# Opening an adaLN block by channel halves: order of the first loads, of the first columns and of head 0

## The edit

The opening works by channel halves and no longer by token halves. The identity is loaded ahead of the first columns; these come in two transfers, ordered so that each holds shift and scale of one channel half. Of the weights of heads 0 and 1 each head has a transfer of its own, head 0's ahead of the values' and head 1's behind the rotation table. The table holds the 512 key positions only; VectorE makes the 256 query positions from it (times 1/128) after it has landed. The second columns' transfer and their reductions move behind the start of head 0's rotation. All eight turns run in one go, into one bank for each channel half, with eleven matmuls of `keep_warm` behind them (before: two between the halves and twelve behind). VectorE takes half 0 of h as soon as its two columns are reduced, ScalarE half 1. Head 0's weights are split before the values', their low part by VectorE and no longer by GpSimd, and TensorE projects head 0 before the values of block 0. One hunk is left out: it declares semaphores for the new transfers.

```diff
@@ -53,14 +53,14 @@
     STEP_TURNS += [("gu", _g, 0), ("gu", _g, 1), ("d", _g - 1, 0)]
 STEP_TURNS.append(("d", GROUPS - 1, 0))
 LATE = H - 3
-WARM_FIRST, WARM_TURN, WARM_NORM = 12, (2, 12), (1, 2, 0)
+WARM_FIRST, WARM_TURN, WARM_NORM = 12, 11, (1, 2, 0)
 LASTS = [(m, t) for t in LAST_TILES for m in (H - 2, H - 1)]
 
 
 BK_K, BK_Q, BK_V, BK_Y = 0, 1, 6, 7
 BK_S = [3, 2]
 BK_T = [5, 4]
-BK_H = [[2, 4], [3, 5]]
+BK_H = [2, 4]
 BK_ROWS = 0
 
 BK_GATE, BK_UP, BK_TURN = [0, 1], [2, 3], [4, 5]
@@ -148,7 +148,8 @@
         rot_f = ab("rot_f", [P, T + Q])
         rot_hi = ab("rot_hi", [P, 2, T + Q], F32R)
         rot_lo = ab("rot_lo", [P, 2, T + Q], F32R)
-        product = [cosx[:, q * M:(q + 1) * M] for q in range(3)] + [sinx[:, 0:M]]
+        product = [[cosx[:, q * M:(q + 1) * M] for q in range(3)] + [sinx[:, 0:M]],
+                   [xn[:, q, :] for q in range(2 * C)]]
         negmax = ab("negmax", [P, 2, QT])
         rowsum = ab("rowsum", [P, 2, QT])
         rinv = ab("rinv", [P, 2, QT])
...
@@ -366,6 +370,10 @@
                 reach(sp, wlo_qk, 2 * (pair - 1))
                 sp.dma_start(raw_qk[:, pair % 2], wqk[pair]).then_inc(ld_qk[pair % 2], 16)
 
+            def load_head(m):
+
+                sp.dma_start(raw_qk[:, 0, m], wqk[0][:, m]).then_inc(ld_head[m], 16)
+
             def load_v(g):
                 reach(sp, wlo_v, C * (g - 1))
                 sp.dma_start(raw_v[:, g % 2], wv[g]).then_inc(ld_v[g % 2], 16)
@@ -385,15 +393,17 @@
             sp.dma_start(xn[:, 0:2, :], x[:, 0:2, :]).then_inc(ld_x[0], 16)
             sp.dma_start(c_both[:, :], c_rows).then_inc(ld_c, 16)
             sp.dma_start(xn[:, 2:4, :], x[:, 2:4, :]).then_inc(ld_x[1], 16)
-            sp.dma_start(wcols_sb[:, 0], wcols[:, 0]).then_inc(ld_mod[0], 16)
             sp.dma_start(id_f[:, :], ident).then_inc(ld_id, 16)
+            for b in range(C):
+                sp.dma_start(wcols_sb[:, 0, 2 * b:2 * b + 2], wcols[:, 0, 2 * b:2 * b + 2]).then_inc(ld_mod[b], 16)
+            load_head(0)
             load_v(0)
-            load_qk(0)
-            sp.dma_start(wcols_sb[:, 1], wcols[:, 1]).then_inc(ld_mod[1], 16)
-            sp.dma_start(rope_sb[:, :, :], rope).then_inc(ld_rope, 16)
+            sp.dma_start(rope_sb[:, :, 0:T], rope).then_inc(ld_rope, 16)
+            load_head(1)
+            load_v(1)
+            sp.dma_start(wcols_sb[:, 1], wcols[:, 1]).then_inc(ld_mod2, 16)
             load_qk(1)
             sp.dma_start(mask[:, :], maskf).then_inc(ld_mask, 16)
-            load_v(1)
             load_o(0)
             load_o(1)
             sp.dma_start(wrows_sb[:, :, :], wrows).then_inc(ld_gates, 16)
@@ -443,11 +453,11 @@
                                                 wrows_sb[:, c, n * M:(n + 1) * M], start=(c == 0), stop=(c == C - 1))
                 last.then_inc(rows_done, 1)
 
-            def turn_h(half):
-                for j in range(2 * half, 2 * half + 2):
+            def turn_h():
+                for j in range(TB):
                     pe.wait_ge(normed, j + 1)
                     for c in range(C):
-                        last = nc.tensor.transpose(PS[:, BK_H[half][c], j % 2 * P:(j % 2 + 1) * P],
+                        last = nc.tensor.transpose(PS[:, BK_H[c], j * P:(j + 1) * P],
                                                    xn[:, j, c * P:(c + 1) * P], id_f[:, :])
                 last.then_inc(h_turned, 1)
 
@@ -456,6 +466,8 @@
                 reach(pe, roped, m)
                 j = m % 2
                 for c in range(C):
+                    if m == 0:
+                        pe.wait_ge(hlo_done[c], 1)
                     mm3(PS[:, BK_K, :], qk_hi[:, j, c, 0], qk_lo[:, j, c, 0], h_hi[:, c, :], h_lo[:, c, :],
                         c == 0, c == C - 1)
                 for c in range(C):
@@ -551,14 +563,10 @@
             pe.wait_ge(idle_set, 1)
             keep_warm(WARM_FIRST, BK_Y)
             pe.wait_ge(ld_id, 16)
-            turn_h(0)
-            keep_warm(WARM_TURN[0], BK_Y)
-            turn_h(1)
-            keep_warm(WARM_TURN[1], BK_Y)
-            pe.wait_ge(hlo_done[0], 1)
+            turn_h()
+            keep_warm(WARM_TURN, BK_Y)
+            project_qk(0)
             project_v(0)
-            pe.wait_ge(hlo_done[1], 1)
-            project_qk(0)
             project_v(1)
             project_v(2)
             project_qk(1)
@@ -683,7 +691,10 @@
                 return nc.scalar.activation(dst, src, ACT.Copy)
 
             def split_qk(m):
-                act.wait_ge(ld_qk[m // 2 % 2], 16 * (m // 4 + 1))
+                if m < 2:
+                    act.wait_ge(ld_head[m], 16)
+                else:
+                    act.wait_ge(ld_qk[m // 2 % 2], 16 * ((m // 2 + 1) // 2))
                 reach(act, qk_done, m - 1)
                 copy(qk_hi[:, m % 2], raw_qk[:, m // 2 % 2, m % 2]).then_inc(whi_qk, 1)
 
@@ -779,8 +790,6 @@
             nc.scalar.activation(c_row, c_row, ACT.Silu).then_inc(silu_c, 1)
             nc.scalar.activation(c_silu[:, :, :], c_both[:, M:M + C].unsqueeze(2).to_broadcast([P, C, P]),
                                  ACT.Silu).then_inc(silu_c, 1)
-            for c in range(C):
-                split_v(0, c)
 
             def shift_scale(dst, src, slot, b):
 
@@ -788,24 +797,24 @@
                 return nc.scalar.activation(dst, src, ACT.Identity, bias=mod[:, o + b:o + b + 1],
                                             scale=mod[:, o + C + b:o + C + b + 1])
 
+            act.wait_ge(h_dve, 1)
+            copy(h_hi[:, 0], h_f[:, 0]).then_inc(hhi_done, 1)
             act.wait_ge(cols_ready, 2 * C)
-            for half in range(2):
-                tok = slice(half * Q, (half + 1) * Q)
-                act.wait_ge(h_turned, half + 1)
-                shift_scale(h_f[:, 1, tok], PS[:, BK_H[half][1], 0:Q], 0, 1).then_inc(h_act, 1)
-                if half == 1:
-                    split_qk(0)
-                act.wait_ge(h_act, half + 1)
-                act.wait_ge(h_dve, half + 1)
-                copy(h_hi[:, :, tok], h_f[:, :, tok]).then_inc(hhi_done, 1)
+            act.wait_ge(h_turned, 1)
+            shift_scale(h_f[:, 1], PS[:, BK_H[1], :], 0, 1).then_inc(h_act, 1)
+            act.wait_ge(h_act, 1)
+            copy(h_hi[:, 1], h_f[:, 1]).then_inc(hhi_done, 1)
+            split_qk(0)
+            for c in range(C):
+                split_v(0, c)
             split_qk(1)
+            v_copy(0)
+            split_v(1, 0)
+            v_copy(1)
+            rot_high(0)
+            split_v(1, 1)
+            v_copy(2)
             split_qk(2)
-            v_copy(0)
-            for c in range(C):
-                split_v(1, c)
-            v_copy(1)
-            v_copy(2)
-            rot_high(0)
             v_copy(3)
             split_o(0)
             load_table(1, ACT.Exp)
@@ -933,40 +942,49 @@
                     last = nc.vector.bn_aggr(meanvar[:, j, :], stats[:, j, :])
                 last.then_inc(var_ready, 1)
 
-            def mod_columns(n):
-
-                dve.wait_ge(ld_mod[n], 16)
-                dve.wait_ge(silu_c, 1)
-                for q in range(2 * C):
-                    o = 2 * C * n + q
-                    reach(dve, cols_ready, o - 2 * C + 1)
-                    nc.vector.tensor_tensor_reduce(product[q], c_row[:, :], wcols_sb[:, n, q, :], 1.0, float(q >= C),
-                                                   ALU.mult, ALU.add, mod[:, o:o + 1]).then_inc(cols_ready, 1)
-                dve.wait_ge(cols_ready, 2 * C * (n + 1))
-
-            def shifted_tokens(half):
-                tok = slice(half * Q, (half + 1) * Q)
-                dve.wait_ge(h_turned, half + 1)
-                nc.vector.tensor_scalar(h_f[:, 0, tok], PS[:, BK_H[half][0], 0:Q], mod[:, C:C + 1], mod[:, 0:1],
+            def mod_columns(n, b):
+
+                for q in range(2):
+                    o = 2 * C * n + q * C + b
+                    nc.vector.tensor_tensor_reduce(product[n][2 * b + q], c_row[:, :], wcols_sb[:, n, 2 * b + q, :], 1.0,
+                                                   float(q), ALU.mult, ALU.add, mod[:, o:o + 1]).then_inc(cols_ready, 1)
+
+            def shifted_tokens():
+
+                dve.wait_ge(cols_ready, 2)
+                dve.wait_ge(h_turned, 1)
+                nc.vector.tensor_scalar(h_f[:, 0], PS[:, BK_H[0], :], mod[:, C:C + 1], mod[:, 0:1],
                                         ALU.mult, ALU.add).then_inc(h_dve, 1)
 
-            def low_tokens(half):
-                tok = slice(half * Q, (half + 1) * Q)
-                dve.wait_ge(hhi_done, half + 1)
-                nc.vector.tensor_tensor(h_lo[:, :, tok], h_f[:, :, tok], h_hi[:, :, tok].bitcast(F32),
-                                        ALU.subtract).then_inc(hlo_done[half], 1)
+            def low_tokens(c):
+
+                dve.wait_ge(hhi_done, c + 1)
+                if c > 0:
+                    dve.wait_ge(h_act, 1)
```

(46 more changed lines are left out.)

## The program it belongs to

```python
mod = (silu(c) @ wmod).reshape(4, 6, 1, 256)        # sa, ca, ga, sb, cb, gb
h = layernorm(x) * (1 + ca) + sa
q, k, v = h @ wq, h @ wk, h @ wv                    # 16 heads of 128; q and k get rotary positions
p = softmax(q k^T / 128 - 1e30 * (i < j))
x = x + ga * ((p @ v) @ wo)
h = layernorm(x) * (1 + cb) + sb
w, sel = top_k(softmax(h @ router_w.T), 8); w = w / sum(w)
x = x + gb * sum_e w_e * ((silu(h @ wg_e) * (h @ wu_e)) @ wd_e)     # 32 experts of width 96
```

## Baseline

| | us |
|---|---|
| median of 3 runs | 204.59 (203.98 to 205.07) |
| the profiled execution's own time | 204.68 |
| its span on the slowest core, core 7 | 202.9 (the cores: 201.3 to 202.9) |
| TensorE busy | 190.3 (94%) |
| VectorE, ScalarE, GpSimd busy | 135.1, 135.0, 133.7 |

### One profiled run, no edit

One profiled execution on the slowest core, in us unless ns is written; L12 is line 12 of the kernel. 1 busy time (PEld: TensorE's weight loads), 2 busy tenths in 40 slices (PEclk: granted clock), 3 DMA queues, 4 the chain that ended last, 5 costly groups with the idle time before them and its releaser, 6 DMA issues.

```text
span 202.9 us, 3649 instructions; the slowest of 8 cores (201.3 to 202.9 us)
## 1 busy us (share of the span) xinstructions
PE 190.3 (94%) x1189; PEld 169.3 (83%) x1189; DVE 135.1 (67%) x328; ACT 135.0 (67%) x296; POOL 133.7 (66%) x88
## 2 busy tenths in 40 slices
PE   7189999999999999999999999996999999999993
PEld 2057678889989989799999999884999999999992
DVE  2569889779765777865787679847397352434544
ACT  2552669798987989788789878554775566464230
POOL 0047627799979999996987983422399976885000
PEclk9859999999999999999999999999999999999999
DMA  5999960298603003207700020000016666020001
GB/s 150 225 274 321 322 250 8 70 273 318 223 0 103 3 0 117 91 0 188 229 2 3 0 79 3 0 0 3 0 44 210 230 219 204 34 78 0 3 0 52
DMA packets 6498, 21.96 MB, mean 108 GB/s; under 512 B 848, under 2 KB 1360, under 8 KB 6480
## 3 DMA queue, kind: packets, MB, share of 16 engines
q1 hardware_dynamic: 6480, 21.73, 34.6%
HBM read 21.46 MB, written 0.26 MB: 107 GB/s over the span
## 4 chain that ended last, share of the span: by engine, by line
PE 71%; POOL 10%; DVE 5%; DMA 4%; ACT 4%; issue 3%; SPq 1%; DVEq 0%; ACTq 0%; POOLq 0%
PE PS L429 18%; PE PS L431 17%; PE PS L430 17%; PE PS L512 7%; DMA id_f<-ident 4%; PE PS L498 4%; POOL rot_lo L1194 4%; PE PS L645 3%; PE PS L436 2%; POOL rot_f L1221 2%; POOL gu_lo L1194 2%; PE PS L525 2%; POOL qk_lo L1194 1%; POOL v_lo L1194 1%; ACT rot_hi L683 1%
## 5 line engine op out<-in xcount | busy, mean ns | idle before, releaser
L1194 POOL TENSOR_TENSOR gu_lo<-raw_gu,gu_hi 128x768 fp32r<-128x768 f32 x16 | 29.3, 1846 | 7.6 <-ACT gu_hi L683 4.6
L1194 POOL TENSOR_TENSOR rot_lo<-rot_f,rot_hi 128x768 fp32r<-128x768 f32 x14 | 25.8, 1843 | 9.4 <-ACT rot_hi L683 9.3
L1221 POOL TENSOR_TENSOR rot_f<-cosx,sinx 128x768 f32<-128x768 f32 x14 | 28.1, 2008 | 3.7 <-DVE sinx L984 3.7
L1161 DVE SCALAR_TENSOR_TENSOR hv<-PS,w_tok,sil 128x96 f32<-128x96 f32 x64 | 15.7, 311 | 21.4 <-PE PS L431 19.5
L980 DVE TENSOR_TENSOR cosx<-PS,rope_sb 128x768 f32<-128x768 f32 x16 | 15.3, 957 | 16.9 <-PE PS L431 16.9
L753 ACT ACTIVATE prob<-PS,negmax 128x256 f32<-128x256 f32 (+1 forms) x31 | 17.6, 574 | 11.7 <-DVE negmax L991 11.7
L1194 POOL TENSOR_TENSOR qk_lo<-raw_qk,qk_hi 128x512 fp32r<-128x512 f32 x16 | 21.5, 1347 | 3.1 <-ACT qk_hi L683 3.0
L429 PE MATMUL PS<-h_hi,qk_hi 128*128 128x512 f32 (+1 forms) x64 | 22.0, 344 | 0.7 <-DVE sinx L984 0.4
L429 PE MATMUL PS<-gu_hi,h_hi 128*128 128x384 f32 x64 | 22.0, 344 | 0.4 <-DVE h_lo L1110 0.4
L431 PE MATMUL PS<-gu_hi,h_lo 128*128 128x384 f32 x64 | 21.7, 338 | 0.0
L430 PE MATMUL PS<-gu_lo,h_hi 128*128 128x384 f32 x64 | 21.6, 338 | 0.0
(11 more groups left out here) (133 smaller groups left out, 560.5 us busy)
## 6 DMA issues: line engine op xcount, KB each, us to landing
raw_gu<-wgu SPq DMA_DIRECT2D x8, 768.0 KB, 5.8
raw_qk<-wqk SPq DMA_DIRECT2D x8, 512.0 KB, 5.4
raw_d<-wd SPq DMA_DIRECT2D x8, 384.0 KB, 4.1
raw_v<-wv SPq DMA_DIRECT2D x4, 512.0 KB, 10.8
raw_o<-wo SPq DMA_DIRECT2D x4, 512.0 KB, 11.4
wcols_sb<-wcols SPq DMA_DIRECT2D x2, 512.0 KB, 10.7
rope_sb<-rope SPq DMA_DIRECT2D x1, 768.0 KB, 13.7
xn<-x SPq DMA_DIRECT2D x2, 256.0 KB, 3.9
```

The source lines that it names most:

```text
L1161: last = nc.vector.scalar_tensor_tensor(hv[:, s % HV, cols], up[:, cols], w_tok[:, t, g * GE + e:g * GE + e + 1], sil[:, s % SIL, cols], A ...
L1194: return nc.gpsimd.tensor_tensor(dst, src, hi.bitcast(F32), ALU.subtract)
L1221: nc.gpsimd.tensor_tensor(rot_f[:, :], cosx[:, :], sinx[:, :], ALU.add).then_inc(rotated, 1)
```

## Timing with the edit

Slower: a run takes 1.7% more time than it did.

| | before | changed |
|---|---|---|
| median | 205.22 us (6 runs; 204.59 in the 3 runs known ahead) | 208.31 us (6 runs) |
| ratio | | 1.017, 95% interval 1.014 to 1.020 |
| the profiled execution's own time | 204.68 | 208.5 |
| spans of the cores | 201.3 to 202.9 | 202.2 to 206.7 |

The change made the kernel 1.7% slower; 202.4 us was forecast, at most 204.6. Some runs, here one on either side (222.1 and 225.7 us), fall into a slower state of the chip and count in the medians, but not in the ratios, which compare the other runs. The profiled core is again core 7.

A forecast was written before the change was run, and what follows sets the result against it. TensorE was taken to bound the kernel, busy over 90% of nearly every slice after the opening. An earlier first projection (1.8 us) and smaller gaps (0.4) sum to 2.2 us, giving 202.4 us, between 200.8 and 204.6.

The forecast's parts named there:

- Identity and turns sooner: In the opening: identity, asked for ahead of the first columns, lands by about 9 us, not 11.09; all turns by 9.9.
- First projection at 15.0, which should give 1.8 us: End of the opening: head 0 is projected first, at 15.0 us in place of 16.84, a gain of 1.8 us.
- The chain over half 1: Opening, after columns at 11: reductions to 11.8, ScalarE shift to 12.9, roundings to 13.5 and 14.1, low part to 15.0.
- the way to the other side: Opening: identity near 11, chain no shorter, TensorE idle, lower clock for 1 to 2 us; about 206.0 us; chance of slower 0.09.
- Head 0's rotation, forecast 3.5 us sooner than 20.81: After head 0's projection: its rotation starts about 3.5 us sooner than 20.81.
- Little lost at the values: Behind head 0's projection: the values' low part should end near 17.5 us, when that projection ends, so little is lost.
- gaps that shrink by 0.4 us: Projections up to score 0: TensorE took 10.8 us for about 10.4 us of work; the gaps may shrink by 0.4.
- 1 us is slack: VectorE, head 0's rotation: the second columns' reductions go between its steps, where 1 us is slack.

## Review

### Why the kernel became slower, and which steps of the prediction failed

The main cause: the reductions of the second modulation columns were moved from before head 0's rotation to between its steps and head 1's rotation. The last two of them stand there where nothing hides them, and beside GpSimd's subtractions they take up to 1.5 us each in place of 0.42. With the reductions spread over later heads and all else as changed, the kernel took 204.55 us, as before the change (ratio 0.9999, interval 0.9965 to 1.0034; changed: 1.017). With the reductions left where they are and GpSimd's last two subtractions put behind them, it took 204.97 us (1.0008, 0.9984 to 1.0033). Both runs kept the rest of the change.

- **Identity and turns sooner.** The forecast was the identity by about 9 us and all turns by 9.9. Right: on core 7 the last turn ended at 9.0, against 13.95 before, and the turns waited for the normalised x alone.
- **First projection at 15.0, which should give 1.8 us.** The direction was right, the size was halved: on core 7 it started at 15.91, 0.93 us sooner. The chain over half 1 (the second channel half of h) was laid out as if its two reductions began when their columns landed. On VectorE they stand behind half 0's reductions and its 0.81 us shift, and were done at 13.0, not at 11.8. The terms behind it were no larger than forecast (the shift took 0.78 us for 1.1, the low part 0.68 for 0.9). The 1.8 us were also read off core 7, the latest of the eight: in the profile of before its turns start at 11.13 and its first projection at 16.84, on the other seven cores the turns start at 8.3 to 10.5 and the projection at 14.4 to 16.2. In the changed kernel the first projection starts at 14.9 to 16.2 on the eight cores, and the median core gained 0.3 us (15.75, now 15.49).
- **The clock at the start, left out of the sum.** The low clock was only the way to the other side. It came: after 4.54 us idle, the clock was 0.50, and head 0's projection, of 12 matmuls, took 4.2 us (15.9 to 20.1) where it took 2.3 before (18.4 to 20.7, granted clock 0.99). Head 0's rotation, forecast 3.5 us sooner than 20.81, started at 20.25, and the first matmul of head 0's score at 27.81 on core 7, before 27.66. This ate the gain, but is not the slowdown: the kernel with the spread reductions has the same wait (4.5 us) and clock (0.50) on its core 7 and no loss.
- **Little lost at the values, and gaps that shrink by 0.4 us.** The low part of the values' weights was forecast near 17.5; it ended at 18.0 to 19.2 on the eight cores, and three cores that had the full clock waited 0.8 to 1.7 us for it. The shrinking gaps show at the full clock alone. With 28 matmuls for 11 ahead of head 0 and the reductions spread, seven cores took 9.9 to 10.8 us from the first projection to head 0's score, where the eight cores of the kernel before took 10.7 to 11.8. That kernel took 203.78 us, ratio 0.9956 (0.9928 to 0.9984), so 0.9 us of the forecast 2.2 is in the design, but not where the forecast had it: on those seven cores the first projection started at 15.3 to 16.9, no sooner than before, as the 28 matmuls run until then.
- **"1 us is slack" for the second columns' reductions.** This step failed and turned the sign. The slack is VectorE's wait of 0.92 us ahead of `rot_lo`, in the timeline of before, core 7:

```profile
26.55 1.06 DVE L1044 TENSOR_TENSOR rot_lo<-rot_f,rot_hi 128x768 fp32r<-128x768 f32 x1 [0.92 <-ACT rot_hi L683]
...
27.53 0.94 DVE L980 TENSOR_TENSOR cosx<-PS,rope_sb 128x768 f32<-128x768 f32 x1
```

It was real for one pair: on core 7 of the changed kernel that pair ran in 0.8 us inside the wait for the rounding, and `rot_lo` waited another 0.23. The second pair stands after `rot_lo`, with no slack: whatever it takes, head 1's rotation starts later, and head 2's projection needs the banks that this rotation frees. The sum had no term for it, and the one price that the prediction has for a reduction is 0.42 us, from the opening, where GpSimd was idle. The pair took 2.9 us, TensorE waited 2.41 us (1.0 to 2.5 on the eight cores), and behind waits of 2.0 to 2.5 us the clock fell on four cores, which cost core 7 another 1.56. In the kernel before, with this move alone, the cost was 1.3 us (ratio 1.0064, 1.0037 to 1.0091): there the second pair took 0.41 to 0.42 us each on every core, and on the slowest one GpSimd's subtractions ended at 26.4 and the second pair began at 27.8. The other parts of the change moved GpSimd's work into that spot: it makes head 2's low part behind the values' of the second group and no longer ahead of them, and on core 7 the two ended at 28.1 (values) and 29.6 (head 2), before at 26.8 and 22.8.
- **The trace of before had the sign of it.** The first of the second columns' reductions took 1.51 us at 17.68 beside GpSimd's `qk_lo`, the later ones 0.41 and 0.42:

```profile
15.64 3.26 POOL L1194 TENSOR_TENSOR qk_lo<-raw_qk,qk_hi 128x512 fp32r<-128x512 f32 x2
...
17.68 1.51 DVE L943 CUSTOM_DVE_ANT_0 cosx<-c_both,wcols_sb 128x256 f32<-128x256 f32 x1
...
19.12 0.41 DVE L943 CUSTOM_DVE_ANT_0 cosx<-c_both,wcols_sb 128x256 f32<-128x256 f32 x1
```

In the changed kernel the reduction that began at 26.89 ended 0.3 us after the subtraction that ran from 26.58 to 28.13, and it took 0.42 once that subtraction came later. So one asks of each VectorE instruction that is moved whether a GpSimd instruction stands over its new place; by the row at 17.68, a reduction there would have been priced at up to 1.5 us. The Trainium skill, page "SBUF — State Buffer", section "SBUF: two separate sides", has VectorE instructions with two SBUF inputs and GpSimd instructions that read SBUF share a port pair under an exclusive lock, where the one that comes second is blocked until the other ends. The traces agree, by the two ends 0.3 us apart.

Behind the wait of 2.41 us, core 7's matmuls of 512 columns still follow each other every 0.23 us until 34.0, at full clock, and are at the lower one from there to 37.7 (0.43 us apart). Such a wait isn't certain to lower the clock: of eight cores in the changed kernel the four with 2.0 us and more had it, and with 22 matmuls for 11 ahead of head 0 two cores with 2.0 us kept 1.00 while a third fell to 0.66. The page "TensorE: Matmul & The Clock Gate" of the Trainium skill, section "HAM oscillation — how this bites in real kernels", tells of a TensorE that waits for data between blocks of work and starts each block at the lower clock. The trace agrees at the opening (4.54 us idle, then 0.50 from the first projection on), and only in part behind the 2.41 us, where the block began at full clock and the clock fell 1.2 us into it.

What stays open: where the missing 1.3 us of the forecast gain went in the run with 28 matmuls. Three things are known: the first projection started no sooner there; TensorE waited 0.6 us for probabilities near 72 us on all eight cores, and on none in the kernel before; and core 7's wait of 1.8 us for the values' low part, with a clock of 0.66 behind it, belongs to an execution of 205.08 us and does not explain the median of 203.78. A kernel with the values' weights earlier was not tried.

### What to carry to other kernels

A short instruction moved into "slack" must be priced at its new neighbour's, not its old: look at what GpSimd reads at that time, and at whether the instruction stands before or after the wait that makes the slack. A start that comes sooner is worth nothing where TensorE gets there idle and at the lower clock; and a wait of 2 us in its stream can cost more than 2 us (here 2.41 and 1.56 behind it). With eight cores, read all eight: the slowest decides, and an edit that leaves one of them slow (22 matmuls for 11: seven cores at 202.4 to 203.9 us, one at 206.2) leaves the time as it was. And a gain that is read off the latest core is not the gain of the others: core 7's first projection stood at 16.84, theirs at 14.4 to 16.2.

### What the runs showed of the hardware

- What a GpSimd instruction beside it costs shows as busy time of the VectorE instruction, not as idle time before it: 1.51 us for a reduction of 256 elements beside a GpSimd subtraction, 0.41 without. It went with which of the two began first: a sum of two SBUF tiles of 768 elements on VectorE took 1.92 us when it began 0.18 us behind a subtraction (changed kernel, core 7), and 0.96 when it began 0.49 us ahead of one, which then took 1.62 (reductions spread over later heads, core 0). A product of PSUM and SBUF took 0.95 either way.
- GpSimd pays too: on core 7 its subtraction over 512 elements took 1.55 us beside the reductions and 1.29 beside the rotation.
- On core 7 the low clock behind the wait cost more than half of the wait again: 2.41 us of waiting and 1.56 us of slower matmuls. On core 2, after 1.9 us of waiting, the clock stayed at 1.00.
